# Picking rows of two embedding tables at a time with 512-wide one-hot rows

**Profile.** How to read it: one execution, slowest core, us unless ns; L and a number is a source line. 1 busy time by engine, 2 the same in 40 slices (tenths; PEclk the granted TensorE clock), 3 DMA queues, 4 the chain that set the end, 5 groups by cost and what they waited for, 6 DMA issues and landing times.

```text
span 404.9 us, 8977 instructions
## 1 busy us (share of the span) xinstructions
PE 359.3 (89%) x2932; PEld 347.4 (86%) x2932; DVE 298.3 (74%) x798; ACT 214.5 (53%) x350; POOL 278.3 (69%) x295
## 2 busy tenths in 40 slices
PE   0488756999999998999799998999799979989997
PEld 0477756999999997999799998999799979989986
DVE  4289673996699757996599668995599666993542
ACT  2047481563846365465656376456547374467523
POOL 6777777777777777777777777777777777772000
PEclk9859995999999998999999999999999998999999
DMA  6587686252525354346925494538725363430230
GB/s 158 153 209 200 159 78 186 67 145 76 146 59 135 86 84 126 93 122 71 149 52 147 77 86 123 121 92 80 141 60 150 71 98 107 113 105 26 39 74 0
DMA packets 51549, 43.14 MB, mean 107 GB/s; under 512 B 32775, under 2 KB 45447, under 8 KB 51534
## 3 DMA queue, kind: packets, MB, share of 16 engines
q1 hardware_dynamic: 42318, 24.05, 32.7%
q0 software_dynamic: 9216, 18.89, 17.5%
HBM read 36.94 MB, written 5.98 MB: 106 GB/s over the span
## 4 chain that ended last, share of the span: by engine, by line
PE 33%; DMA 23%; POOL 18%; DVE 10%; issue 10%; SPq 3%; ACT 2%; DVEq 0%; POOLq 0%; ACTq 0%
POOL rows L332 18%; PE ring_g L416 13%; DMA rows<-in_tbl,idx 11%; DMA stage<-in_tbl 5%; PE ring_m L372 5%; DVE onehot L652 5%; PE ring_m L373 5%; DMA rows<-in_tbl,ids_all 4%; PE ring_t L383 3%; DVE zc L743 2%; DVE tab_lo L760 2%; SPq L290 2%; DMA z<-scratch 2%; PE ring_g L423 1%; PE ring_g L424 1%
## 5 line engine op out<-in xcount | busy, mean ns | idle before, releaser
L332 POOL DMA_INDIRECT rows<-in_tbl,idx x252 | 241.6, 959 | 76.8 <-issue 74.7
L652 DVE TENSOR_SCALAR onehot<-idb,rowid 125x256 fp32r<-125x256 int32 x512 | 163.5, 389 | 11.6 <-DMA idb<-in_col_ids 10.3
L372 PE MATMUL ring_m<-onehot,tab_hi 125*128 125x256 f32 x512 | 134.5, 299 | 20.9 <-DVE onehot L652 10.3
L373 PE MATMUL ring_m<-onehot,tab_lo 125*128 125x256 f32 x512 | 129.8, 288 | 0.0
L416 PE MATMUL ring_g<-et 128*123 128x108 f32 x1024 | 122.7, 278 | 3.0 <-issue 1.0
L416 PEld LDWEIGHTS ring_g<-et 128*123 128x123 f32 x1024 | 118.9, 194 | 5.3 <-issue 3.2
L372 PEld LDWEIGHTS ring_m<-onehot,tab_hi 125*128 125x128 f32 x512 | 100.7, 197 | 24.8 <-issue 21.0
L373 PEld LDWEIGHTS ring_m<-onehot,tab_lo 125*128 125x128 f32 x512 | 101.2, 198 | 0.0
L743 DVE COPY zc<-ring_g 27x216 f32<-27x216 f32 x128 | 68.9, 538 | 33.1 <-PE ring_g L416 30.9
L566 ACT COPY zc<-ring_g 27x216 f32<-27x216 f32 x128 | 67.8, 530 | 47.8 <-PE ring_g L416 47.1
L537 ACT COPY et<-ring_t 128x512 f32<-128x512 f32 (+1 forms) x80 | 76.7, 1033 | 12.8 <-PE ring_t L383 12.2
(11 more groups left out here) (82 smaller groups left out, 287.0 us busy)
## 6 DMA issues: line engine op xcount, KB each, us to landing
idb<-in_col_ids SPq DMA_DIRECT2D x8, 896.0 KB, 15.2
scratch<-zc SPq DMA_DIRECT2D x28, 182.2 KB
rows<-in_tbl,idx POOLq DMA_INDIRECT x252, 13.6
stage<-in_tbl SPq DMA_DIRECT2D x8, 448.0 KB
z<-scratch SPq DMA_DIRECT2D x16, 117.0 KB
idb<-in_col_ids SPq DMA_DIRECT2D x8, 128.0 KB, 3.7
dense_x<-in_r_dense_x SPq DMA_DIRECT2D x8, 128.0 KB
z<-scratch SPq DMA_DIRECT2D x8, 104.0 KB
```

The lines of the kernel that those rows point to most:

```text
L332: pool.indirect_dma_start(out=rows[:, t, k, :], out_offset=None, in_=tables[f], in_offset=bass.IndirectOffsetOnAxis(ap=indices[:, k:k + 1] ...
L372: nc.tensor.matmul(out, tab_hi[0:ROWS, j, c, :], chosen, start=(c == 0), stop=False)
L373: nc.tensor.matmul(out, tab_lo[0:ROWS, j, c, :], chosen, start=False, stop=(c == CH - 1)).then_inc(onehot_used, 1)
L652: nc.vector.tensor_scalar(onehot[0:ROWS, onehot_slot(j, c), :], idb[0:ROWS, j, :], rowid[0:ROWS, c:c + 1], None, ALU.is_equal).then_inc(on ...
```

**Timings so far.**

| | before |
|---|---|
| time, median of 3 runs | 407.68 us (406.75 to 407.81) |
| the profiled execution: span | 404.9 us |
| PE busy | 359.3 us (89%) |
| PEld busy | 347.4 us (86%) |
| DVE (VectorE) busy | 298.3 us (74%) |
| POOL (GpSimd) busy | 278.3 us (69%) |
| ACT (ScalarE) busy | 214.5 us (53%) |
| one-hot comparisons, DVE | 512, 389 ns mean, 163.5 us |
| picks, PE, high and low part | 2 x 512 matmuls of 256 columns |

**Reference program.**

```python
e = jnp.stack([tbl_0[ids[:, 0]], ..., tbl_25[ids[:, 25]]], axis=1)   # 2048 x 26 x 128
combined = jnp.concatenate([e, r_dense_x[:, None, :]], axis=1)       # 2048 x 27 x 128
z = jnp.einsum('bfd,bgd->bfg', combined, combined)[:, TRIU_I, TRIU_J]  # 351 pairs
h = jnp.concatenate([z, r_dense_x], axis=1)
h = jnp.maximum(h @ W_top1 + b_top1, 0.0)   # 479 -> 512
h = jnp.maximum(h @ W_top2 + b_top2, 0.0)   # 512 -> 256
y = h @ W_top3
```

**Patch.** Comparison and pick now go by pairs of tables (`jj`, four a block) in place of single tables (`j`, eight a block). One comparison covers both tables of a pair (512 wide), and four matmuls of 256 columns use it: high and low part of each table's chunk, into the two halves of one PSUM bank. The one-hot buffer has the same size, 8 slots of twice the width. The loop of a block has 4 steps in place of 8: the transposes of group 0 stand three ahead of step 2 and two ahead of step 3 (before: two, two and one ahead of steps 4, 5 and 6 of 8), and all of layer 1 of the block before follows the picks of step 3 (before: half after step 6, half after step 7). In block 0 a pair is compared once its second table is split.

```diff
-        onehot = sb("onehot", [P, 2 * CH, C], f32r)
+        onehot = sb("onehot", [P, CH, 2, C], f32r)
...
-        STEPS = NT
-        T_STEP = 4
+        SLOTS = CH
+        STEPS = PAIR
+        T_STEP = 2
...
-        L1_STEP = 6
+        L1_STEP = 3
...
-            return range(TU)[2 * (j - T_STEP):2 * (j - T_STEP) + 2] if j >= T_STEP else []
+            return range(TU)[3 * (jj - T_STEP):3 * (jj - T_STEP) + 3] if jj >= T_STEP else []
...
-                tabs = slice(1, NT) if part else slice(0, 1)
+                tabs = slice(2, NT) if part else slice(0, 2)
...
                 for c in range(CH):
-                    pe.wait_ge(onehot_ready, (b * NT + j) * CH + c + 1)
-                    chosen = onehot[0:ROWS, onehot_slot(j, c), :]
-                    nc.tensor.matmul(out, tab_hi[0:ROWS, j, c, :], chosen, start=(c == 0), stop=False)
-                    nc.tensor.matmul(out, tab_lo[0:ROWS, j, c, :], chosen,
-                                     start=False, stop=(c == CH - 1)).then_inc(onehot_used, 1)
+                    pe.wait_ge(onehot_ready, (b * PAIR + jj) * CH + c + 1)
+                    for h in range(2):
+                        out = ring_m[jj % 2][:, h * C:(h + 1) * C]
+                        chosen = onehot[0:ROWS, onehot_slot(jj, c), h, :]
+
+                        nc.tensor.matmul(out, tab_hi[0:ROWS, 2 * jj + h, c, :], chosen, start=(c == 0 and h == 0), stop=False,
+                                         skip_group_check=True)
+                        last = nc.tensor.matmul(out, tab_lo[0:ROWS, 2 * jj + h, c, :], chosen, start=False, stop=(c == CH - 1),
+                                                skip_group_check=True)
+                    last.then_inc(onehot_used, 1)
...
-                        for o in (2 * (j - L1_STEP), 2 * (j - L1_STEP) + 1):
+                        for o in range(L1_UNITS):
...
-                if j == L1_STEP + 1 and mlp_inside(b):
+                copy_picked(b, j)
+                if j == L1_STEP and mlp_inside(b):
                     relu1(b - 1, [0, 1])
-                if j % 2 == 1:
-                    copy_picked(b, j // 2)
-                if j == L1_STEP + 1 and mlp_inside(b):
                     relu1(b - 1, [2, 3])
...
-                if j >= 1:
-                    step(0, j - 1)
-            step(0, NT - 1)
+                if j in (3, 5):
+                    step(0, j // 2 - 1)
+            for j in range(STEPS - 2, STEPS):
+                step(0, j)
...
-                    nc.vector.tensor_scalar(onehot[0:ROWS, onehot_slot(j, c), :], idb[0:ROWS, j, :],
+                    nc.vector.tensor_scalar(onehot[0:ROWS, onehot_slot(jj, c), :, :].rearrange("p h s -> p (h s)"),
+                                            idb[0:ROWS, 2 * jj:2 * jj + 2, :].rearrange("p h s -> p (h s)"),
                                             rowid[0:ROWS, c:c + 1], None, ALU.is_equal).then_inc(onehot_ready, 1)
...
-                if j >= 1:
-                    compare(0, j)
+                if j % 2 == 1 and j >= 3:
+                    compare(0, j // 2)
...
-                for j in range(2, STEPS):
+                for j in range(1, STEPS):
                     compare(b, j)
```

More of the change, by code:

```diff
@@ L210, in mlp_inside, with onehot_slot, turns0 @@
             return not (early(b, 1) or last_block(b))
-        def onehot_slot(j, c):
-            return (j % 2) * CH + c
-        def turns0(j):
-            return range(TU)[2 * (j - T_STEP):2 * (j - T_STEP) + 2] if j >= T_STEP else []
+        def onehot_slot(jj, c):
+            return (jj * CH + c) % SLOTS
+        def turns0(jj):
+            return range(TU)[3 * (jj - T_STEP):3 * (jj - T_STEP) + 3] if jj >= T_STEP else []
         def turns1(b, t, u):
@@ L301, in next_inputs @@
             def next_inputs(b):
-                sp.wait_ge(onehot_ready, b * NT * CH)
+                sp.wait_ge(onehot_ready, b * PAIR * CH)
                 for part in range(2):
@@ L355, in _, with pick_rows @@
         def _(pe):
[L356 to L361, removed]
+            def pick_rows(b, jj):
+                if not early(b * PAIR + jj, 2):
+                    pe.wait_ge(picked_copied, b * PAIR + jj - 1)
+                if jj == 0 and not early(b, 2):
                     pe.wait_ge(y_ready, b - 1)
                 if early(b, 1):
-                    pe.wait_ge(hi_ready, j + 1)
-                    pe.wait_ge(lo_ready, j + 1)
-                out = ring_m[(j // 2) % 2][:, (j % 2) * C:(j % 2 + 1) * C]
+                    pe.wait_ge(hi_ready, 2 * jj + 2)
+                    pe.wait_ge(lo_ready, 2 * jj + 2)
                 for c in range(CH):
-                    pe.wait_ge(onehot_ready, (b * NT + j) * CH + c + 1)
-                    chosen = onehot[0:ROWS, onehot_slot(j, c), :]
-                    nc.tensor.matmul(out, tab_hi[0:ROWS, j, c, :], chosen, start=(c == 0), stop=False)
-                    nc.tensor.matmul(out, tab_lo[0:ROWS, j, c, :], chosen,
-                                     start=False, stop=(c == CH - 1)).then_inc(onehot_used, 1)
+                    pe.wait_ge(onehot_ready, (b * PAIR + jj) * CH + c + 1)
[7 more added lines that the diff above has]
+                    last.then_inc(onehot_used, 1)
             def transpose_rows(b, t, u):
@@ L525, in copy_picked @@
             def copy_picked(b, jj):
-                act.wait_ge(onehot_used, (b * NT + 2 * jj + 2) * CH)
+                act.wait_ge(onehot_used, (b * PAIR + jj + 1) * CH)
                 src = ring_m[jj % 2][:, :].rearrange("d (h q t g) -> d h q t g", h=2, q=Q, t=TL)
@@ L602, in step @@
             def step(b, j):
-                if j == 2:
+                if j == 1:
                     copy_dense(b)
@@ L643, in _, with compare @@
         def _(dve):
-            def compare(b, j, chunks=range(CH)):
-                if j <= 1 and chunks[0] == 0:
-                    dve.wait_ge(idb_loaded[j], (b + 1) * 16)
+            def compare(b, jj, chunks=range(CH)):
+                if jj <= 1 and chunks[0] == 0:
+                    dve.wait_ge(idb_loaded[jj], (b + 1) * 16)
                 for c in chunks:
-                    n = (b * NT + j) * CH + c
-                    if not early(n, 2 * CH):
-                        dve.wait_ge(onehot_used, n - 2 * CH + 1)
-                    nc.vector.tensor_scalar(onehot[0:ROWS, onehot_slot(j, c), :], idb[0:ROWS, j, :],
+                    n = (b * PAIR + jj) * CH + c
+                    if not early(n, SLOTS):
+                        dve.wait_ge(onehot_used, n - SLOTS + 1)
+                    nc.vector.tensor_scalar(onehot[0:ROWS, onehot_slot(jj, c), :, :].rearrange("p h s -> p (h s)"),
+                                            idb[0:ROWS, 2 * jj:2 * jj + 2, :].rearrange("p h s -> p (h s)"),
                                             rowid[0:ROWS, c:c + 1], None, ALU.is_equal).then_inc(onehot_ready, 1)
@@ L717, in compare_ahead @@
                 first = GU - 2
-                share = 2 * CH // (TL * GU - first) + 1
-                for n in range(2 * CH)[share * (use - first):share * (use - first + 1)] if use >= first else []:
+                share = CH // (TL * GU - first) + 1
+                for n in range(CH)[share * (use - first):share * (use - first + 1)] if use >= first else []:
                     compare(b, n // CH, range(n % CH, n % CH + 1))
```

**Estimate beforehand.** The prediction took GpSimd's gathers as the bound, with only the start of block 1's gathers and the tail able to move: 407.7 - 2.4 (tail) + 0.7 (late `idx`) = 406.0 us, range 402.8 to 409.2.

**Outcome.** Run time went up by 3.7%.

The changed kernel takes 421.92 us (median of 4 runs, 420.01 to 423.80) against 407.22 us before (median of 4 runs, 406.63 to 407.81): slower by 3.7%, ratio 1.0374 with a 95% interval of 1.0336 to 1.0411. The prediction said 406.0 us, so it missed by 16 us and on the wrong side. Only fast runs are set against each other; one run of a later kernel, 429.13 us, was a slow one and is left out.

What follows compares the result with a forecast made beforehand.

Steps and rivals of the forecast that it cites:

- the gathers set the pace, one each 1.26 us: From block 1 on, 252 gathers start between 49.6 and 366.8 us; waits for `idx` before them sum to 2.1 us.
- so those 317 us stay: Time over which block 1's and later gathers start, claimed unchanged because the change adds and removes no gather or matmul.
- a 512-wide comparison takes 0.58 us: VectorE estimate scaled from subtractions (0.42 to 0.69 us); 0.31 us for 256 wide, 0.05 us saved per pair of chunks.
- the tail behind the picks shrinks by 2.4 us: Block 7: picks claimed to end near 362.4 in place of 365.4 us; of those 3 us, 2.4 counted.
- `idx` of block 1 is ready at 49.4 us, 0.7 us too late: Start: block 0's whole-pair last comparison and later ScalarE copies delay `idx` from 46.8 us, shifting everything behind by 0.7 us.
- the strongest way to slower: Block 0's transposes, behind ScalarE's table casts, bring `idx` 5 us late; half the tail's gain, about 409 us; slower overall 0.23.

**Why the prediction was wrong.**

The main cause of the measured 14.7 us is that a 512-wide comparison in VectorE's fast form holds up the gathers that GpSimd is issuing, and the gathers set the pace. Gathers under comparisons take 1.11 us in place of 0.95; all 288 together take 18.9 us more (255.8 + 40.5 = 296.3 against 241.6 + 35.8 = 277.4 us). With two 256-wide comparisons in place of the wide one, and all else as changed, the kernel takes 411.8 us in place of 421.9, with the gathers back at 961 ns and all 288 at 279.6 us. Here "fast form" means that VectorE makes the 512 columns in 0.44 us; a comparison cut so that it is slower leaves the gathers alone, as told below.

- *That the gathers set the pace, one each 1.26 us, with hardly a wait for `idx`:* right for both kernels, only that it is now one each 1.32 us. It is the reason why a cheaper VectorE brought nothing.
- *That the change adds and removes no gather, "so those 317 us stay":* **this step failed.** The 317 us are the time from the first gather that uses `idx` to the last. The count stayed, the cost of one did not: a gather takes 1015 ns on the mean in place of 959, and it is now 331.3 us. I took the duration of an instruction on an untouched engine for a constant, while the change altered what runs beside it. The kernel before gave two hints. Its gathers beside a burst of 40 narrow comparisons kept their 0.95 us, but about once per gather a comparison was followed after 0.45 to 0.47 us in place of 0.26: the two engines already got in each other's way, and VectorE did the waiting. And gathers that begin while a subtraction runs took longer, 1.09 us beside one of 0.42 us, 1.64 and 1.69 us beside two of 1.2 us in block 0.
- *That a 512-wide comparison takes 0.58 us:* wrong in size. It takes 0.44 us (16 of them in 7.02 us in block 7), so the 256 columns more cost 0.13 us, not 0.27. I had scaled from a subtraction, which reads two tensors, and a comparison reads one. This fast form is what GpSimd pays for: cut so that 528 columns take 0.67 us, the comparison no longer disturbs the gathers (0.95 us under it); that kernel takes 418.0 us, and GpSimd then waits for `idx` instead (8.9 us).
- *That the tail behind the picks shrinks by 2.4 us, because TensorE waits less for VectorE in the last block:* right in direction, but by luck. Behind the start of the last gather there are 36.4 us in place of 38.1, so 1.7 us. But the picks ended at 382.6 us, not at 362.4, and in the last block VectorE waited 2.7 us for TensorE. The tail is shorter because the gathers are later than all else: with two narrow comparisons, and the gathers on time, it is 38.8 us.
- *That `idx` of block 1 is ready at 49.4 us, 0.7 us too late:* wrong, and the sum does not come out of its own figures, as 49.4 still lies ahead of the first gather at 49.6. A delay of some 0.8 us between a late `idx` and its gather, as seen with two narrow comparisons (ready at 52.2, gather at 53.0), has to be added. In the changed kernel `idx` is ready at 48.8 us, and the first gather that uses it starts at 54.3 us, because the gathers of block 0, at 1126 ns in place of 995, end later. The 4.7 us lost there are again slow gathers, some beside wide comparisons and some beside subtractions that the change did not touch (four of 1.76 to 2.32 us, where before there were two of 1.64 and 1.69).
- *That the strongest way to slower is ScalarE's order in block 0:* a real stall (8.3 us of TensorE with two narrow comparisons), but a small price. Moving ScalarE's copies ahead of the last table casts gave nothing with the wide comparison (421.7 us) and 1.1 us with two narrow ones (410.7 in place of 411.8). That kernel still loses 2.8 us against the kernel before. The traces show where: until block 2's gathers begin (98.8 us in place of 95.7) and behind the start of the last gather (39.3 us in place of 38.1), not in the blocks between. Which part of the new order does it was not isolated.

The rule that I left out is in the Trainium skill: its page "SBUF — State Buffer", section "Who interferes with whom", says that VectorE in a two-port mode and GpSimd contend for one pair of ports, that a comparison with a scalar can enter that mode, and that descriptors for GpSimd's DMAs then have to wait. This case agrees in kind, with 1.11 against 0.95 us per gather. That section of the Trainium skill also says that whoever issues first holds the ports and the other is blocked fully. The traces agree for the narrow comparisons in that VectorE is the one that waits: with two of 256 columns 99 of 101 gathers hold back one comparison, by some 0.2 us, and stay at 0.95 us themselves. But the comparisons before it, beside the same gather, start their usual 0.26 us apart, so a block over the whole gather does not show. No run here looks at the ports themselves. The Trainium skill's page "VectorE: DVE Perf Modes", section "What auto-detection actually checks", says that the two-port form is taken when there is one source, source and destination are in SBUF, and their outermost dimensions are both even or equal. That agrees with 0.67 us for the comparison cut into one run of 528 and 33 groups, against 0.44.

**What to carry to other kernels.**

Where GpSimd issues gathers back to back, the price of a VectorE instruction is also what it does to the gather beside it; take the mean of a gather under such instructions from the trace before making them wider, under the longer ones that already run too (here the subtractions), and see which of the two engines waits. A larger, more efficient instruction on an engine with time to spare can slow the engine that has none. When a change adds no work to the pacing engine, "its time stays" is still an assumption, to be priced as a rival.

**What the runs showed of the hardware.**

The harm does not grow with the columns alone. Comparisons of 256 columns (0.31 us each, in bursts of 40) left gathers at 0.95 us, those of 512 columns (0.44 us) brought them to 1.11, and the 528 columns in the slower form (0.67 us) left them at 0.95. The narrow ones pay themselves: without a gather beside them they start 0.26 us apart, and about once per gather the next one starts only after 0.45 to 0.47 us. With the slower form neither side waits: such comparisons start 0.67 us apart with gathers beside them. Why the wait falls mostly on the gather with wide comparisons and on VectorE with narrow ones is not shown.

In the kernels before and after, seven gathers begin 0.1 to 0.4 us into a subtraction of 1.2 us, and all seven end 0.82 us after it does.
